# A DCT attention-and-convolution layer: value and low products on four 64x64 tiles, forward stage with a scaled matrix

**Profiler page.** One profiled execution on the slowest core, in us unless ns is written; L12 is line 12 of the kernel. 1 busy time (PEld: TensorE's weight loads), 2 busy tenths in 40 slices (PEclk: granted clock), 3 DMA queues, 4 the chain that ended last, 5 costly groups with the idle time before them and its releaser, 6 DMA issues. The chain is left out here.

```text
span 4242.9 us, 153132 instructions
## 1 busy us (share of the span) xinstructions
PE 3751.9 (88%) x69392; PEld 2329.2 (55%) x69392; DVE 2733.6 (64%) x3200; ACT 2379.6 (56%) x3721; POOL 1593.6 (38%) x1125
## 2 busy tenths in 40 slices
PE   4797767899999999999999999999999999789998
PEld 1343335666666666666666666666666666533333
DVE  5655525667676776676667676676676766546666
ACT  2454435666666666666666666666666666422322
POOL 0000001545554555455455554455555454600000
PEclk9898888999999999999999999999999999999999
DMA  6675432132323232222223232222223223199999
GB/s 245 237 278 214 181 137 49 38 66 49 70 48 65 50 70 57 54 61 60 57 48 67 55 62 57 57 63 54 57 57 70 57 48 67 32 338 404 404 405 360
DMA packets 738168, 514.39 MB, mean 121 GB/s; under 512 B 610464, under 2 KB 612640, under 8 KB 727328
## 3 DMA queue, kind: packets, MB, share of 16 engines
q1 hardware_dynamic: 694048, 370.88, 31.7%
q10 hardware_dynamic: 34816, 67.12, 4.1%
q0 software_dynamic: 8704, 67.11, 3.9%
HBM read 303.19 MB, written 201.85 MB: 119 GB/s over the span
## 5 line engine op out<-in xcount | busy, mean ns | idle before, releaser
L700 DVE SCALAR_TENSOR_TENSOR psum<-m_h,m_tap_w,psum 128x1024 f32<-128x1024 f32 x1024 | 1320.3, 1289 | 33.7
L497 POOL TENSOR_TENSOR m_hi<-m_hi,m_xc 128x1024 f32<-128x1024 f32 x128 | 303.3, 2369 | 766.4 <-ACT m_hi L549 766.4
L503 POOL TENSOR_TENSOR m_sq<-m_qk 128x512 f32<-128x512 f32 x256 | 266.6, 1041 | 705.8 <-ACT m_qk L579 705.8
L1052 PE MATMUL psum<-i_z_sb,i_idct_h 128*128 128x512 f32 x1024 | 457.3, 600 | 57.2 <-DMA i_z_sb<-z_dram 57.2
L275 PE MATMUL psum<-f_xn,f_dct_h 128*128 128x512 f32 x1024 | 450.9, 604 | 12.8 <-ACT f_xn L235 12.8
L579 ACT ACTIVATE m_qk<-psum 128x512 f32<-128x512 f32 x512 | 309.2, 604 | 159.5 <-PE psum L835 159.5
L835 PEld LDWEIGHTS psum<-m_wqk,m_xd 64*128 64x128 f32 x4096 | 260.5, 191 | 249.0 <-ACT m_qk L579 168.0
L835 PE MATMUL psum<-m_wqk,m_xd 64*128 64x128 f32 x4096 | 306.0, 288 | 97.3 <-ACT m_qk L579 68.5
L1052 PEld LDWEIGHTS psum<-i_z_sb,i_idct_h 128*128 128x128 f32 x1024 | 190.4, 191 | 324.1 <-issue 323.2
L814 PE MATMUL psum<-m_dct_w,m_y_st 128*128 128x128 f32 x2560 | 336.7, 283 | 34.4 <-DMA m_y_st<-y_dram 34.4
L1087 ACT ACTIVATE i_x_sb<-i_x_sb,offset,gain 128x1024 f32<-128x1024 f32 x128 | 151.9, 1235 | 361.5 <-DMA i_x_sb<-x 361.5
(11 more groups left out here) (87 smaller groups left out, 6210.1 us busy)
## 6 DMA issues: line engine op xcount, KB each, us to landing
m_y_st<-y_dram SPq DMA_DIRECT2D x256, 320.0 KB, 5.5
f_x_sb<-x POOLq DMA_DIRECT2D x32, 2048.0 KB, 15.3
y_dram<-f_y_sb SPq DMA_DIRECT2D x64, 1024.0 KB, 6.9
z_dram<-m_out SPq DMA_DIRECT2D x256, 256.0 KB, 4.0
i_z_sb<-z_dram SPq DMA_DIRECT2D x256, 256.0 KB, 9.6
i_x_sb<-x SPq DMA_DIRECT2D x128, 512.0 KB, 11.6
result<-i_o_sb ACTq DMA_DIRECT2D x128, 512.0 KB, 7.6
m_coef<-coef SPq DMA_DIRECT2D x32, 512.0 KB, 6.4
```

What stands on the lines that cost most here:

```text
L497: nc.gpsimd.tensor_tensor(part, part, xc[:, rows], ALU.add).then_inc(u_done, 1)
L503: nc.gpsimd.tensor_tensor(sq[:, 4 * j:4 * j + 4, 1, :], part, part, ALU.mult).then_inc(squared, 1)
L700: nc.vector.scalar_tensor_tensor(out=conv_acc, in0=rows, scalar=tap_w[:, t:t + 1], in1=conv_acc, op0=ALU.mult, op1=ALU.add).then_inc(tap_s ...
L1052: last = nc.tensor.matmul(psum[:, 2 * (n % 4) + q, :], idct_h[:, k, m * P:(m + 1) * P], z_sb[:, slot, k, q, :], start=(k == 0), stop=(k == 1))
```

**Old kernel.**

| | us |
|---|---|
| three runs, median (lowest to highest) | 4260.69 (4252.36 to 4266.28) |
| profiled execution, its own time | 4244.61 |
| its span | 4242.9 |
| TensorE matmul busy | 3751.9 (88%) |
| VectorE busy | 2733.6 (64%) |
| ScalarE busy | 2379.6 (56%) |
| GpSimd busy | 1593.6 (38%) |

**Computes.**

```python
x_dct = DCT along w, then along h, of groupnorm(x)          # per image, 256x256, 64 channels
x_tri = 8x8 blocks of x_dct                                 # 1024 blocks an image, 64 positions, 64 channels
q, k, v = l2norm(x_tri @ Wq), l2norm(x_tri @ Wk), x_tri @ Wv
attn  = softmax(q k^T * rescale)                            # per block and head, 16x16
x_low = (attn v) @ proj_w + proj_b
h1    = gelu(conv3x3_depthwise(gelu(conv1x1(x_dct)))); x_conv = h1 + x_dct
x_high = gelu(conv1x1(x_conv)) + x_conv
x_out = coef * x_low + (1 - coef) * x_high + x_dct
result = x + (IDCT along w, then along h, of x_out)
```

**Modification.** In the forward phase ScalarE no longer normalises. It scales the DCT matrix by each row's inverse deviation once per image (`dct_s`), TensorE multiplies raw input by it, a small matmul makes the mean's contribution, and VectorE adds that as `row_bias`. Input goes in parts of 1024 columns with nine slots (before: quarters of 2048, a whole image resident), and outputs are stored in 512-column pieces. The loops are unrolled.

In the mix phase `v` and `rw` lie by width half: blocks of the left half of the width in partitions 0 to 63, of the right half in 64 to 127. `values` uses four 64x64 tiles with `v_w[r, r]` instead of a 128x128 block-diagonal weight, and fills two banks per call; `project` likewise, with eight 32x32 tiles in turn; `low` takes two banks at a time and alternates four 64x64 tiles. `RING`, ScalarE's order and the order of the low quarters (`LOW_ORDER`) follow.

```diff
-RING = [("dct", 0), ("dct", 1), ("r", 0), ("dct", 2), ("dct", 3), ("r", 1), ("dct", 4), ("c1", 0), ("r", 2),
-        ("c1", 1), ("c1", 2), ("r", 3), ("c1", 3), ("c1", 4),
+RING = [("dct", 0), ("dct", 1), ("dct", 2), ("r", 0), ("r", 1), ("dct", 3), ("dct", 4), ("c1", 0), ("c1", 1),
+        ("r", 2), ("r", 3), ("c1", 2), ("c1", 3), ("c1", 4),
...
+LOW_ORDER = (0, 2, 1, 3)
 LOW_BANKS = (3, 4, 5, 3)
...
             def _(pool):
+                for n in range(B * PARTS):
+                    b, col = n // PARTS, n % PARTS * PART
+
+                    wait(pool, right_full, (n - F_SLOTS + 1) * 2 * PART_TILES)
+                    for k in range(2):
+                        pool.dma_start(x_sb[:, n % F_SLOTS, k], x_view[b, :, k, :, col:col + PART]
+                                       ).then_inc(x_loaded[n % F_SLOTS], 16)
...
+                for n in range(PARTS):
+                    row_stats(n)
+                group_stats(0)
+                for n in range(B * PARTS):
+                    add_sides(n)
+                    if n + PARTS < B * PARTS:
+                        row_stats(n + PARTS)
+                    if n % PARTS == PARTS - 1 and n + 1 < B * PARTS:
+                        group_stats(n // PARTS + 1)
...
+                    for k in range(2):
+                        nc.scalar.activation(dct_s[:, b % 2, k, :], dct_h[:, k, :], ACT.Identity, scale=rstd[:, k:k + 1]
+                                             ).then_inc(scaled, 1)
...
                 def low(n):
                     if not live(n, 2):
                         return
-                    for q in range(4):
-                        if q == 0 and live(n, 0):
+                    for pair in range(2):
+                        if live(n, 0):
                             wait(pe, rk_used, n, 1, 1)
-                        if q == 1 and live(n, 0):
                             wait(pe, s_used, n, 1, 1)
-                        if q == 3:
+                        if pair:
                             wait(pe, low_used, n, 4, -7)
...
+                            for wide_half in range(2):
+                                spot = 2 * pair + wide_half
+                                r = slice(64 * wide_half, 64 * wide_half + 64)
+                                bank = psum[:, LOW_BANKS[LOW_ORDER[spot]], :].rearrange("p (r w) -> p r w", r=K)
+                                for h in range(2):
+                                    last = nc.tensor.matmul(bank[64 * h:64 * h + 64, :, 8 * m:8 * m + 8],
+                                                            rw[par(n, 2)][r, h, 8 * pair + m, :],
+                                                            v[par(n, 2)][r, h, 8 * pair + m, :], start=True, stop=True)
+                                if m == 7:
+                                    last.then_inc(low_full, 1)
...
-                    nc.tensor.matmul(ring_tile(n, "v", j), v_w,
-                                     xd[par(n, 0)][:, 8 * j:8 * j + 8].rearrange("p w k -> p (w k)"),
-                                     start=True, stop=True).then_inc(ring_full, 1)
...
+                    banks = [ring_tile(n, "v", 2 * part + h) for h in range(2)]
+                    for wide_half in range(2):
+                        blocks = slice(16 * wide_half + 8 * part, 16 * wide_half + 8 * part + 8)
+                        for h in range(2):
+                            r = slice(64 * h, 64 * h + 64)
+                            last = nc.tensor.matmul(banks[h][64 * wide_half:64 * wide_half + 64, :], v_w[r, r],
+                                                    xd[par(n, 0)][r, blocks].rearrange("p w k -> p (w k)"),
+                                                    start=True, stop=True)
+                            if wide_half:
+                                last.then_inc(ring_full, 1)
...
+                    banks = [ring_tile(n, "r", 2 * part + h) for h in range(2)]
+                    for m in range(8):
+                        for wide_half in range(2):
+                            nb = 16 * wide_half + 8 * part + m
                             blk = nb % 2 * T2 + nb // 2
                             for h in range(2):
...
+                                for g in range(2):
+                                    r = slice(64 * h + 32 * g, 64 * h + 32 * g + 32)
+                                    to = slice(64 * wide_half + 32 * g, 64 * wide_half + 32 * g + 32)
+                                    last = nc.tensor.matmul(banks[h][to, m * C:(m + 1) * C],
+                                                            probs[r, blk].rearrange("p s e -> p (s e)"), wp[r, :],
+                                                            start=True, stop=True)
+                                if m == 7 and wide_half:
+                                    last.then_inc(ring_full, 1)
```

More of the change, by code:

```diff
@@ L32 @@
 COLS = HW * C
[L33 to L38, removed]
+PART = 1024
+PARTS = COLS // PART
+PART_TILES = PART // BANK
+F_TILES = COLS // BANK
+F_SLOTS, Y_SLOTS, LEFT_KEPT = PARTS + 1, 3, 4
 LEFT_BANKS, RIGHT_BANKS = 2, 4
@@ L87, in forward_phase @@
         group_mean = sb("group_mean", [P, 2])
+        neg_mean = sb("neg_mean", [P, 2])
         spread = sb("spread", [P, 2])
@@ L91, in forward_phase @@
         rstd = sb("rstd", [P, 2])
-        shift = sb("shift", [P, 2])
+        row_bias = sb("row_bias", [P, 2, 2])
         consts_loaded = sem("consts_loaded")
-        x_loaded = [sem(f"x_loaded{q}") for q in range(QUARTERS)]
+        x_loaded = [sem(f"x_loaded{i}") for i in range(F_SLOTS)]
         zeroed = sem("zeroed")
         stats_done = sem("stats_done")
+        aggregated = sem("aggregated")
         group_mm = sem("group_mm")
@@ L100, in forward_phase @@
         std_done = sem("std_done")
-        xn_ready = sem("xn_ready")
+        rstd_ready = sem("rstd_ready")
+        scaled = sem("scaled")
+        bias_full = sem("bias_full")
+        bias_ready = sem("bias_ready")
         left_full = sem("left_full")
-        left_ready = sem("left_ready")
+        left_kept = sem("left_kept")
         right_full = sem("right_full")
         right_used = sem("right_used")
-        y_stored = [sem(f"y_stored{i}") for i in range(2)]
+        y_stored = [sem(f"y_stored{i}") for i in range(Y_SLOTS)]
         pad_stored = sem("pad_stored")
@@ L109, in forward_phase, with wait @@
         y_rows = y_dram.rearrange("b h g w c -> b h g (w c)")
+        def wait(eng, sem_, value):
+            if value > 0:
+                eng.wait_ge(sem_, value)
         with nc.Block() as block:
@@ L120, in _ @@
                                      ).then_inc(pad_stored, 16)
[L121 to L130, removed]
+                for t in range(B * F_TILES):
+                    b, col = t // F_TILES, t % F_TILES * BANK
+                    sp.wait_ge(right_used, 2 * t + 2)
+                    for m in range(2):
+                        sp.dma_start(y_rows[b, 1 + m * P:1 + (m + 1) * P, :, col:col + BANK],
+                                     y_sb[:, t % Y_SLOTS, m]).then_inc(y_stored[t % Y_SLOTS], 16)
                 sp.wait_ge(pad_stored, 2 * B * 16)
-                for slot in range(2):
-                    sp.wait_ge(y_stored[slot], B * QUARTERS * 32 + 1)
+                for slot in range(Y_SLOTS):
+                    sp.wait_ge(y_stored[slot], len(range(slot, B * F_TILES, Y_SLOTS)) * 32)
             @block.gpsimd
             def _(pool):
[L137 to L143, removed]
+                for n in range(B * PARTS):
[4 more added lines that the diff above has]
+                                       ).then_inc(x_loaded[n % F_SLOTS], 16)
             @block.vector
@@ L148, in _ @@
                 nc.vector.memset(eps[:], 1e-5).then_inc(zeroed, 1)
[L149 to L154, removed]
@@ L156, in row_stats @@
-                def row_stats(b, q):
-                    dve.wait_ge(x_loaded[q], b * 32 + 32)
+                def row_stats(n):
+                    dve.wait_ge(x_loaded[n % F_SLOTS], n // F_SLOTS * 32 + 32)
                     for k in range(2):
                         for g in range(2):
[L161 to L164, removed]
+                            for t in range(PART_TILES):
+                                spot = g * (COLS // BANK) + n % PARTS * PART_TILES + t
+                                last = nc.vector.bn_stats(stats[:, k, spot, :],
+                                                          x_sb[:, n % F_SLOTS, k, g, t * BANK:(t + 1) * BANK])
+                    if n % PARTS == PARTS - 1:
@@ L188, in group_stats @@
[L188 to L220, removed]
+                    nc.vector.reciprocal(rstd[:], std[:]).then_inc(rstd_ready, 1)
@@ new lines, in group_stats, with add_sides @@
+                    dve.wait_ge(rstd_ready, b + 1)
+                    nc.vector.tensor_scalar(gain[:, 2 * b:2 * b + 2], rstd[:], 1.0, None, ALU.add)
+                    nc.vector.tensor_tensor(offset[:, 2 * b:2 * b + 2], neg_mean[:], rstd[:], ALU.mult)
```

(128 more changed lines are left out.)

65 lines of the change are left out of this document (22 added, 43 removed).

**After the run.** Run time went up by 1.7%.

The changed kernel took 4328.32 us (median of 4 runs, 4325.58 to 4342.5) beside 4256.52 us before, a ratio of 1.0173 with a 95% interval of 1.0142 to 1.0204: slower by 72 us, clear of the noise, where 100 us less was forecast. The profiled execution after has a span of 4340.7 us (before 4242.9), TensorE busy 3580.5 us (before 3751.9) at a mean granted clock of 0.925 of full speed (before 0.954). It is the slowest of the four runs after; the profiled execution before was faster than the four timed runs before, so the two profiles lie 98 us apart and not 72.

A forecast was written before the change was run, and what follows sets the result against it. The prediction took TensorE to have no slack in the projection and the mix tail to hang on the softmax chain. From 4260 us, -55 (forward) and -45 (mix) gave 4160 us, range 4085 to 4225.

The forecast's parts named there:

- Forward phase, -55 us forecast: Forward stage: fewer statistics left at three image borders, 43 us; earlier first statistics and no ScalarE normalisation, 12 us.
- Low and values shrink, but not on the path: Mix stage: low and values wait for VectorE and ScalarE, so their shrinking saves nothing; tail put at +0.75 us a period.
- Eight tiles at a time, 1.4 us less a period, and TensorE has no slack there: Mix-stage projection: eight 32x32 tiles instead of four should come near the norms' pace, saving 4 x 0.35 = 1.4 us.
- The mix phase, -45 us forecast: Mix stage: projection's 1.4 us saving against +0.75 us in the value tail, net -0.7 us x 64 periods.
- The strongest way to slower: Mix stage: 64x64 tiles don't overlap, tail grows 2.5 us a period, projection gains nothing; about 4365 us; chance of slower 0.08.

**Why the prediction was wrong.**

The main cause of the 72 us: TensorE's instructions and its clock did not keep up with the packed tiles. In the two profiled executions the mix phase grew by 140 us although TensorE's records needed 292 us less at full clock (an estimate: busy time at the lower level counted half). 237 us came back as waits for other engines, which the forecast had seen. What it had not in its sum were 80 us more of stops that no wait explains, most of them (63 us) in the projection, which had none before, and at most 115 us more lost at the lower clock level (478 us of the mix phase at 1.2 GHz instead of 209).

The stops are late instructions. The faster projection was put into two calls of 256 instructions each. Where a 256-instruction block ended inside it, TensorE stopped for over 1 us in 20 of 126 cases, where none of 126 did before; at those 20 the next 16 KB packet of instructions ended 0.2 to 3.2 us too late, at the other 106 it was there at least 1.1 us early. With TensorE's waits filled by spare matmuls the kernel went from 4328 to 4292 us; with the projection in four calls of 128 instructions as well, at its old pace, no block end in it stopped TensorE and the kernel took 4253 us.

Point by point:

- Forward phase, -55 us forecast (43 at the image borders, 12 at the start): right in kind, a little too large. With this part alone the kernel took 4215.6 us beside 4261.0, 45 us less. TensorE's waits for the group statistics at the three borders fell from 22.3 to 8.1 us each, 43 us in all as forecast, because one part of 1024 columns, not two quarters, is left to be measured when an image ends. The first image's wait fell from 58.7 to 55.7 us only.
- "Low and values shrink, but not on the path": right. They took about 1.6 and 1.5 us less a period, and all of it turned into waits: for VectorE's first low step, for ScalarE's copies of the second convolution and for the value copies, 240 us in all. From low to the next DCT it became 0.76 us longer; 0.75 was forecast.
- "Eight tiles at a time, 1.4 us less a period, and TensorE has no slack there": the size was right (from one call's start to the next group, 2.05 us for 128 records became 1.40 us, 1.3 us a period), the conclusion was not. This is the step that failed. It took the pace of the norms, 64 records in 0.70 us, as a price that any group can have, and every microsecond saved as gained. The trace of before already showed that norms and scores, the only groups at that pace, were the ones that stopped without a wait (39 and 46 us) and that the projection did not; the forecast passed over those lines. With the waits filled, the kernel at the new pace (1.40 us for 128 records) took 4292.1 us and one at a slower pace (1.80 us), still in two pieces, 4291.0 us: in this form the 51 us between these paces, of the 82 us from the old one (2.05 us), were not gained.
- The clock was not in the sum at all. It took every microsecond at full clock, as in the one period that was read. In the 10 of 63 periods that stayed at full clock the change did gain 0.5 us (45.57 us beside 46.08).
- The mix phase, -45 us forecast, measured +113 us (4328.3 against 4215.6). The terms as one period showed them give +49 us for the longer end of each period (0.76 x 64) and -82 us for the projection (0.64 x 2 x 64), -33 us; 146 us are left. Filling the waits gave 36 us back, and splitting the projection 39 us more (31 by the ratios to the kernel before on each chip) although it gave up the new pace. What is left of the 113 us then, 37 us, is less than the longer end of the periods alone would make, 49 us.
- "The strongest way to slower", 64x64 tiles that do not overlap: that was not it. They do overlap: the low product's 128 records took 2.3 us instead of 3.95.

What stays open: how much of the lower clock comes from the waits, from the stops and from the faster records. The stops of the projection are not what holds it down by themselves: with the waits filled, the kernel was at the lower level for 351 us at the new pace, for 286 us at a slower pace with 14 stops (two pieces) and for 287 us at the old pace with none (four pieces). Waits alone did not make a kernel slower: with half of the columns of low and values left out, on the old mix phase, it took 4199.8 us beside 4215.6 with 68 us more of waits. Loading y later left the stops (57.4 us instead of 67.5). With the waits filled as well it brought the kernel from 4292 to 4265 us with 18 stops still there, which no trace explains; so the times alone do not show what the stops cost at the new pace. What makes the next packet of instructions late at some block ends and not at others was not tried.

**What to carry to other kernels.**

Small matmuls packed on more tiles make TensorE use up its instructions faster; before adding up what the tiles save, look in the waits for "issue" on the groups that already run at that pace, and keep matmuls with long columns (a DCT, a convolution) between small pieces. The projection in pieces of half a 256-instruction block had no stops, but at its old pace; norms and scores, in pieces of that size at the faster pace, had them in every kernel. Time saved on TensorE where another engine's chain ends the stretch becomes a wait, and more standing still was followed by a lower clock here. After such a change, read the granted clock and the "issue" waits first, then the busy time: here 244 us less of busy time in 2500 us stood beside a slower kernel.

**What the runs showed of the hardware that was not expected.**

- A stop without a wait comes at the end of a block of 256 TensorE instructions: all 42 stops over 1.5 us in the mix phase of the changed kernel. The longest lasted 4.8 us. TensorE went on about 1.4 us after the end of the next 16 KB packet of its instruction queue.
- In the projection it depended on how much came in one piece: two pieces of 256 instructions had 13 to 22 stops over 1 us in five kernels, also where 128 records took 1.80 us instead of 1.40; four pieces of 128, at the old pace, had none in four kernels.
- More work made a kernel faster: spare matmuls in TensorE's waits took it from 4328 to 4292 us, with the lower clock level at 351 us instead of 478.
- float32 matmuls on four 64x64 tiles overlap well: 64 records of 64 columns in 1.16 us, where two tiles at a time took 3.95 us for 128.
